# The second normalisation writes into x, GpSimd adds the output bias after the turning, and the last image's output products are dealt out anew over its slots

**Profiler page.** How to read it: one execution, slowest core, us unless ns; L and a number is a source line. 1 busy time by engine, 2 the same in 40 slices (tenths; PEclk the granted TensorE clock), 3 DMA queues, 4 the chain that set the end, 5 groups by cost and what they waited for, 6 DMA issues and landing times.

```text
span 371.1 us, 8701 instructions; the slowest of 8 cores (368.0 to 371.2 us)
## 1 busy us (share of the span) xinstructions
PE 304.6 (82%) x3200; PEld 225.5 (61%) x3200; DVE 292.2 (79%) x868; ACT 238.3 (64%) x618; POOL 129.1 (35%) x114
## 2 busy tenths in 40 slices
PE   2695368798986899789889878988998999969875
PEld 1695353364663676567667556757766778846532
DVE  5799996653979878987796899799679997775366
ACT  5796362242976868857456897774698984585114
POOL 6599970353190430830343073034305301000020
PEclk9999999987999999999999999999999999989978
DMA  7991022630000000000000000000000000000000
GB/s 194 325 307 58 2 74 73 55 32 1 2 0 2 4 0 2 2 0 4 2 0 2 3 3 0 2 3 28 2 3 1 2 2 4 30 0 2 0 28 30
DMA packets 9105, 11.86 MB, mean 32 GB/s; under 512 B 4820, under 2 KB 7128, under 8 KB 8936
## 3 DMA queue, kind: packets, MB, share of 16 engines
q1 hardware_dynamic: 8920, 11.28, 11.4%
q10 hardware_dynamic: 144, 0.03, 0.0%
HBM read 9.21 MB, written 2.10 MB: 30 GB/s over the span
## 4 chain that ended last, share of the span: by engine, by line
PE 41%; DVE 23%; ACT 8%; issue 7%; POOL 2%; DVEq 0%; ACTq 0%; POOLq 0%
PE bank L1474 8%; PE bank L1545 5%; DVE i_scaled L1752 4%; PE bank L1420 4%; PE bank L1435 4%; PE bank L1497 4%; DVE i_pt L1767 3%; PE bank L1406 3%; PE bank L1488 3%; DVE i_g L1980 2%; DVE i_ss L1905 2%; ACT i_e L1620 2%; ACT turning L1715 1%; ACT i_pt L1636 1%; PE bank L1391 1%
## 5 line engine op out<-in xcount | busy, mean ns | idle before, releaser
L1620 ACT ACTIVATE i_e<-bank,i_nb,i_rq 128x256 f32<-128x256 f32 x128 | 71.4, 569 | 3.1 <-DVE i_scaled L1752 2.9
L1752 DVE TENSOR_SCALAR_CACHE_REDUCE i_scaled<-bank,i_nrq,i_nru 128x256 f32<-128x256 f32 x128 | 64.2, 538 | 0.8 <-PE bank L1406 0.8
L1636 ACT ACTIVATE i_pt<-bank 128x512 f16<-128x512 f32 x64 | 38.7, 604 | 28.2 <-PE bank L1420 28.2
L1767 DVE TENSOR_TENSOR i_pt<-bank,i_pt 128x512 f16<-128x512 f32 x64 | 44.0, 688 | 13.4 <-ACT i_pt L1636 13.0
L1474 PE MATMUL bank<-k_w,i_xnt 128*128 128x512 f16 x192 | 47.8, 387 | 6.5 <-DVE i_xnt L1842 5.2
L1435 PE MATMUL bank<-i_v,i_pt 128*128 128x64 f16 x768 | 33.6, 194 | 21.2 <-DVE i_pt L1767 15.3
L1358 POOL TENSOR_TENSOR i_rk<-i_ss,k_half 128x16 f32<-128x16 f32 x8 | 23.2, 2906 | 77.6 <-DVE i_ss L1910 77.6
L1435 PEld LDWEIGHTS bank<-i_v,i_pt 128*128 128x128 f16 x768 | 27.4, 99 | 35.3 <-DVE i_pt L1767 28.6
L1420 PE MATMUL bank<-k_consts,i_e 128*128 128x128 f32 x256 | 41.0, 283 | 0.0
L1358 POOL TENSOR_TENSOR i_rq<-i_ss,k_half 128x16 f32<-128x16 f32 x8 | 23.3, 2918 | 36.6 <-DVE i_ss L1854 36.6
L1474 PEld LDWEIGHTS bank<-k_w,i_xnt 128*128 128x128 f16 x192 | 18.4, 101 | 25.4 <-ACT i_ce L1684 4.9
(11 more groups left out here) (277 smaller groups left out, 660.6 us busy)
## 6 DMA issues: line engine op xcount, KB each, us to landing
k_w<-wkv SPq DMA_DIRECT2D x2, 1024.0 KB, 13.8
d_w_t<-wqk_t SPq DMA_DIRECT2D x1, 2048.0 KB, 21.2
k_w<-wq SPq DMA_DIRECT2D x1, 1024.0 KB, 9.6
k_wo<-wo SPq DMA_DIRECT2D x1, 1024.0 KB, 24.3
tokens<-turning SPq DMA_DIRECT2D x4, 256.0 KB, 2.3
out<-x_all SPq DMA_DIRECT2D x4, 256.0 KB, 2.1
x_all<-tokens SPq DMA_DIRECT2D x16, 48.0 KB
t_ct<-x SPq DMA_DIRECT2D x1, 512.0 KB, 6.8
```

Source lines behind the costliest of these rows:

```text
L1620: run(e[h % EXP_BUFS][:, t, :], score_bank(b, h)[:, t * SEQ:(t + 1) * SEQ], ACT.Exp, scale=rq[b.parity][:, t, h:h + 1], bias=nb[:, t, h:h ...
L1636: run(pt[h % 2][:, 0, :, :].rearrange("p k q -> p (k q)"), psum[TURN_BANK][:, :], ACT.Copy).then_inc(s["phi_ready"], 1)
L1752: ts(scaled[t][:, :], score_bank(b, h)[:, t * SEQ:(t + 1) * SEQ], nrq[:, t, h:h + 1], nru[:, t, h:h + 1], ALU.mult, ALU.min, accum_out=nb[ ...
L1767: tt(lo, psum[TURN_BANK][:, :], hi, ALU.subtract).then_inc(s["pt_copied"], 1)
```

**Starting point.**

- median of 3 executions: 373.29 us (373.16 to 373.35)
- the profiled execution: 373.18 us, span of its slowest core (core 0) 371.2 us
- spans of the cores: 368.0 to 371.2 us, granted clock 0.966 to 0.982
- busy share of the span: TensorE 82%, VectorE 79%, ScalarE 64%, GpSimd 35%
- chain that ended last: TensorE 41%, VectorE 23%, ScalarE 8%, issue 7%, GpSimd 2%
- granted TensorE clock, 346 to 350 us, 350 to 354, 354 to 358, 358 to 362: 0.81, 0.81, 0.55, 0.72

**Task.**

```python
h = _L0_tok_ref(log_dt, inv_A_real, A_imag, B_ri, x, 256)
h = concatenate([broadcast(cls_tok), h], axis=1)          # 32 x 257 x 256
h = h + attention(_layernorm(h))                          # 16 heads of 64, output weights Wo
h = h + ffn(_layernorm(h))

def ffn(x):                                               # M = 64, INNER = 16
    s = einsum('btd,dm->btm', x, Win) + bin_
    g = einsum('btmh,mh->btm', relu(s[..., None] * W1 + b1), W2) + b2
    return einsum('btm,md->btd', g, Wout) + bout
```

**Modification.** The second normalisation writes its result into `x[b]` and leaves `h1` as it is. `z2t` turns `x[b]`. GpSimd's addition of the output bias (`x[b] = h1 + b_out`) no longer stands between the power and the normalisation: it is issued two slots after the normalisation and waits until the turning has read `x[b]`. After the power GpSimd now waits for the end of the normalisation before it goes on to its other work. `h1` must stay whole until then, so VectorE waits for it before it writes the next image's `h1`. In the table of the last image, slot 2 gets two output products, slot 3 keeps two (the next ones), and slot 5 has six instead of eight (two of them in both cases those with the class row). The spare products before `z2t` go from 4 to 2 in images 0 to 2, and from 8 to 3 in the last.

```diff
-    {1: _wo[0:6] + _wo[9:11], 3: _wo[11:13], 5: _wo[13:15] + _wo[6:9] + _wo[15:]}]
+    {1: _wo[0:6] + _wo[9:11], 2: _wo[11:13], 3: _wo[13:15], 5: _wo[6:9] + _wo[15:]}]

-SPARE_XT, SPARE_SCORES, SPARE_Z2, SPARE_LAST = 5, 5, [4] * (BATCHES - 1) + [8], 12
+SPARE_XT, SPARE_SCORES, SPARE_Z2, SPARE_LAST = 5, 5, [2] * (BATCHES - 1) + [3], 12
...
                     half_power(rstd2[:, :], mv2[:, :, 1], s["rstd2_ready"])
+                    wait(pool, s["z2_ready"], b, 1, 1)
+                if slot == NORM2_SLOTS[b.add] + 2:
+
+                    back.wait_ready(pool, b, "z2t")
                     pool.tensor_tensor(x[b.add][:, :, :], h1[:, :, :], wt.b_out[:, :].unsqueeze(1).to_broadcast([P, TT, DIM]),
                                        ALU.add).then_inc(s["hb_ready"], 1)
...
                     for c in range(LC):
                         for t in range(TT):
-                            last = tr(bank[:, (c * TT + t) * P:(c * TT + t + 1) * P], h1[:, t, c * P:(c + 1) * P],
+                            last = tr(bank[:, (c * TT + t) * P:(c * TT + t + 1) * P], x[b.add][:, t, c * P:(c + 1) * P],
                                       ident[:, :])
...
                     back.wait_ready(dve, b, "wo")
+                    if b.add:
+                        wait(dve, s["hb_ready"], b + -1, 1, 1)
                     bs.did(tt(h1[:, 0, :], output_bank(b, 0), x[b.add][:, 0, :], ALU.add))
...
                     wait(dve, s["rstd2_ready"], b, 1, 1)
-                    wait(dve, s["hb_ready"], b, 1, 1)
                     for t in range(TT):
-                        bs.did(ts(h1[:, t, :], h1[:, t, :], mv2[:, t, 0:1], rstd2[:, t:t + 1], ALU.subtract, ALU.mult))
+                        bs.did(ts(x[b.add][:, t, :], h1[:, t, :], mv2[:, t, 0:1], rstd2[:, t:t + 1], ALU.subtract, ALU.mult))
```

**Predicted.** The prediction took one chain in the last image's tail, with nothing left to overlap, to bound the kernel where the change acts. Its terms, 1.1 + 1.9 + 2.1 = 5.1 us, gave 368.2 us, range 366.2 to 370.9.

**Outcome.** The edit saved 1.1% of the run time.

The kernel with the change takes 369.24 us (median of 4 executions, 368.45 to 370.57) against 373.32 us before: a ratio of 0.9888, 95% interval 0.9853 to 0.9923, so 4.2 us faster, 2.9 to 5.5 by the interval. The prediction was 368.2 us. The profiled execution took 369.44 us, with a span of 367.7 us on its slowest core (core 4).

What follows compares the result with a forecast made beforehand.

Steps and rivals of the forecast that it cites:

- Output products dealt out anew: Last image, closing slot: two output products leave it for TensorE's idle time in slot 2; 1.1 us gained.
- Turning of the last image 1.9 us sooner: Last image's tail: without the addition and with three spare products instead of eight, the turning starts 1.9 us sooner.
- the spare products set the time more than the addition: Last image before the change: eight spare products, 3.44 us, more than the 1.27 us addition, set when the turning starts.
- little can be lost there: Tail: TensorE's clock was already at 0.55, so a fall of the clock could cost little.
- Images 0 to 2: Normalisation takes 0.74 us instead of 2.09, turning some 1.4 us sooner; half counted, 0.7 us an image, 2.1 us together.
- the even half for each image: Images 0 to 2: of some 1.4 us by which the turning comes sooner, half counted, 0.7 us for each image.
- The way to the other side: Before the turnings: fewer spare products, TensorE's clock falls, every image loses about 2 us, about 375.5 us; slower 0.04.

**Why the prediction was right in direction and too large in size.**

The main cause of the gain is the addition taken out from between the power and the normalisation. With that alone, spare products and output products as before, the kernel ran 2.4 us faster (ratio 0.9935), 1.9 us in the mean of all cores and executions. With the addition left in place and all the rest of the change made, it ran no faster (1.0016), in part because TensorE's clock then fell in image 0 on four of eight cores. Once the addition is moved, fewer spare products are worth 1.1 to 1.3 us more (two kernels on one chip that differ in them alone, both with the output products in their old slots: ratios 0.9935 and 0.9901, mean spans 1.16 us apart), and the output products dealt out anew some 0.5 us. The change as a whole gave 4.2 us (ratio 0.9888), where 5.1 was predicted. In the profiled executions the mean span fell by 4.06 us, and only 3.35 us of it lie in the stages that the change touches. The other 0.7 us lie ahead of every changed instruction, where runs differ by more than that: so much of the nearness to the prediction is luck.

**Output products dealt out anew, predicted 1.1 us, measured 0.54.** The prediction moved two products from the closing slot into an idle gap of slot 2. The gap was there as read: TensorE's wait before the values of head 15 went from 1.42 to 0.55 us. Two things made the gain smaller. The price of the two products was too high: in their run of four they cost 0.87 us at full clock, and the 1.34 us of the prediction was read on one of the two cores whose granted clock was 0.81 there. And the two products had been covering ScalarE's 0.60 us copy of the last turned group: with the old table TensorE goes on to the closing slot 2.45 us after the values of head 15 start, with the new one 2.79 us, 0.34 later, of which it waits 0.26 for the copy. The prediction named this wait and counted almost nothing for it. With the old table put back, the values of head 15 to `h1` took 6.80 us on every core against 6.26 with the new one at full clock.

**Turning of the last image 1.9 us sooner: measured 1.83, but only 1.33 by VectorE's last operation.** The start went from 5.68 to 3.85 us after `h1`. Two things are in it. The normalisation starts 1.31 us sooner (2.92 instead of 4.23 us), which is the addition. The other half microsecond is that before, on six of eight cores, TensorE's clock fell to its lower level during the eight spare products, which then ended later than the normalisation; on the two others the turning started at 5.15 us. The statement that the spare products set the time more than the addition was wrong: cutting them with the addition kept started the turning at 5.15 us and gained nothing at the end, and keeping all eight with the addition moved started it at 4.29 us.

That "little can be lost there", said of the clock in the tail, was the second wrong step of this term: 0.5 us was lost behind the turning. (To the end of the kernel the gain is 1.51 us, but 0.18 of that lies in the two last stores, which the change doesn't touch.) With the change the product with `w_in` ran at the lower level on seven of eight cores, 1.12 to 1.13 us, and the turning on three, up to 1.11 us; with all eight spare products kept the clock was full through both on every core of the profiled execution, they took 0.66 and 0.60 us, and the last image was 0.3 us shorter (15.11 against 15.39 us to VectorE's last operation). But this doesn't show that eight are better there. With the output products in their old slots the kernel with eight spare products took 15.50 us for the same part and the one with three 15.26, as on one core the clock fell during the eight. And by the times fewer spare products were faster in both pairs, by 2.5 and by 1.3 us. What their number is worth in the last image stays open.

The Trainium skill, "TensorE: Matmul & The Clock Gate", section "What's actually happening", says that the clock gate opens on activity and that a throttled TensorE runs at half rate. The trace agrees on the rate: in the kernel before, the eight spare products took 1.90 us at a granted clock of 1.00 and up to 3.58 us at 0.52.

**Images 0 to 2, predicted 2.1 us (0.7 each), measured 1.3.** The prediction read in image 0 that the normalisation waits for the addition and then takes 2.09 us beside GpSimd's scaling of keys, and took this for all three. In image 0 it was so, though the start moved only from 4.22 to 3.68 us after `h1`: the normalisation then took 0.69 us and the turning came 1.5 us sooner. In image 1 the normalisation hadn't waited for the addition but for VectorE's own work (4.23 us after `h1`, before and after); it did shrink from 2.08 to 0.72 us, and the turning came 1.35 us sooner. In image 2 neither held: before the change it took 0.73 us already, and it starts at 4.65 us in both kernels. That was the wrong step of this term, beside the even half for each image. The three stages gave 1.00 us, nothing, and about 0.33 us (0.87 less the 0.54 of the output products). Of the 1.00 us the moved addition gave 0.79 and the fewer spare products 0.21; the gain of image 2 is that of the spare products alone, behind which its turning stands: with all of them kept that stage was 39.65 us against 39.25 (cores at full clock), and with the addition moved alone it was no shorter than before. With the change made in the last image only, the stages of images 0 and 1 went back to 66.72 and 61.14 us, so the 1.0 us is the change's.

The addition did not vanish, it moved to a place where VectorE's next operation on two SBUF inputs waits for it: a subtraction of 8 elements a partition takes 1.24 us instead of 0.15 in images 0 and 1. In image 1 a gate step of 0.35 us takes 1.00 beside the scaling of keys as well. With the addition cut to 8 columns in images 0 to 2 (the rest of the bias left out there), the stage of image 1 shortened by 0.58 us and that of image 0 by 0.22 us. So the moved addition gives back 0.58 us in image 1, where the stage as it is gained nothing. What bounds image 0 beyond the 0.22 us, and what undoing the meeting with the gate step would bring, was not tried.

The Trainium skill, "SBUF — State Buffer", section "Who interferes with whom", says that VectorE and GpSimd share a pair of SBUF ports, which one instruction holds to its end while the other is blocked, and that a `tensor_tensor` with both inputs in SBUF is among those that meet it. The 1.24 us beside an addition of 1.27 us, against 0.15 alone, agree; the gate step, a multiply and add of two SBUF inputs, does the same here (it began at 280.86 us and ended at 281.86, 0.16 us after the scaling of keys).

**The way to the other side was real, and was avoided by the moved addition.** The prediction feared that fewer spare products would let the clock fall and cost about 2 us an image. With the addition kept this happened in image 0 on four of eight cores, for 1.65 us each (68.37 against 66.72 us). With the addition moved TensorE doesn't wait there, and on all cores the stage stayed at 65.5 to 65.7 us, in each of the three profiled kernels that have the fewer spare products and the moved addition in every image.

**What to carry to other kernels.**

When work leaves a chain, ask what it had been covering: here two products had hidden a copy, and 0.34 of their 0.87 us went into waiting for it. Before moving a GpSimd operation, look at which VectorE operations with SBUF inputs run at its new time, however small they are. A wait read in one pass of a loop is looked up in the other passes before it is counted for them. Spare products that hold TensorE's clock are judged by the clock of the work behind them as well as by their own time, over several executions, and are cut only together with the wait that they bridge.

**What was not expected of the hardware.**

- An operation of VectorE on 8 elements a partition took 1.24 us instead of 0.15 because a GpSimd operation of 1.27 us had started 0.05 us before it, on all eight cores alike.
- Eight spare products of 512 columns took 1.90 us where the clock was full and up to 3.58 us where it fell in their midst, in cores of one and the same execution.
- The same instructions at the same distance met a falling clock on some cores and not on others: four of eight in image 0 with the addition kept, one of eight in the last image with the addition moved alone.
